# Context attention: splitting Q and K into bf16 parts inside the attention stage instead of in a stage of its own

**Profile.** How to read it: one execution, slowest core, us unless ns; L and a number is a source line. 1 busy time by engine, 2 the same in 40 slices (tenths; PEclk the granted TensorE clock), 3 DMA queues, 4 the chain that set the end, 5 groups by cost and what they waited for, 6 DMA issues and landing times. The chain is left out here.

```text
span 4368.2 us, 70531 instructions
## 1 busy us (share of the span) xinstructions
PE 3584.1 (82%) x23314; PEld 2258.8 (52%) x23314; DVE 2786.5 (64%) x8764; ACT 2200.4 (50%) x5112; POOL 1334.1 (31%) x1009
## 2 busy tenths in 40 slices
PE   4953882477999799989988998899899976975888
PEld 3731331233677377647764775577467732433455
DVE  4455658554887488658856884787488745545523
ACT  1012231133787488658865884788478722322421
POOL 0001000100665166436624661666166400000000
PEclk6555796677999899989999999999899977986889
DMA  0002400231000100000000000000000004103000
GB/s 21 0 6 57 45 15 0 44 47 32 5 4 5 28 4 5 3 28 5 4 23 9 4 5 22 9 5 5 27 4 5 4 6 70 20 7 74 17 29 10
DMA packets 132936, 77.76 MB, mean 18 GB/s; under 512 B 56010, under 2 KB 124632, under 8 KB 132572
## 3 DMA queue, kind: packets, MB, share of 16 engines
q1 hardware_dynamic: 132572, 73.21, 8.5%
HBM read 52.35 MB, written 13.64 MB: 15 GB/s over the span
## 5 line engine op out<-in xcount | busy, mean ns | idle before, releaser
L1750 PE MATMUL psum<-Wqkv,xs 128*128 128x512 f32 x1152 | 634.8, 640 | 88.9 <-DVE xs L1865 55.0
L1973 POOL TENSOR_TENSOR t<-qk,TB 128x512 f32<-128x512 f32 x384 | 569.2, 1504 | 58.3 <-ACT sqk L2000 58.3
L1923 DVE CUSTOM_DVE_ANT_0 sml<-psum,win,nrq 128x160 f32<-128x160 f32 (+1 forms) x1536 | 471.2, 362 | 179.7 <-PE psum L1774 177.1
L2052 ACT ACTIVATE el<-sml,nml 128x160 f32<-128x160 f32 (+1 forms) x1536 | 510.1, 409 | 47.2 <-DVE nml L1923 45.6
L1978 POOL TENSOR_TENSOR t<-t,t 128x1024 f32<-128x1024 f32 x192 | 458.1, 2386 | 15.1
L1178 ACT ACTIVATE PT<-psum 128x1024 f32<-128x1024 f32 (+1 forms) x256 | 245.6, 969 | 407.4 <-PE psum L1021 223.4
L1796 PEld LDWEIGHTS psum<-VV,pO 128*128 128x128 f32 x3072 | 379.2, 192 | 57.2 <-issue 37.3
L1981 POOL TENSOR_TENSOR t<-t,rt 128x512 f32<-128x512 f32 x192 | 205.7, 1071 | 659.7 <-DVE rt L1888 659.2
L1796 PE MATMUL psum<-VV,pO 128*128 128x65 f32 x3072 | 389.1, 270 | 6.6 <-ACT pO L2067 6.1
L984 PE MATMUL psum<-KS,QS 48*128 48x256 bf16 (+2 forms) x1024 | 196.1, 308 | 186.3 <-DMA KS<-qk_parts 90.2
L1774 PE MATMUL psum<-kTl,qTl 64*128 64x160 f32 (+1 forms) x3072 | 293.7, 310 | 0.0
(11 more groups left out here) (485 smaller groups left out, 6688.3 us busy)
## 6 DMA issues: line engine op xcount, KB each, us to landing
qk_parts<-parts SPq DMA_DIRECT2D x24, 512.0 KB, 2.6
QS<-qk_parts SPq DMA_DIRECT2D x384, 32.0 KB
KS<-qk_parts SPq DMA_DIRECT2D x384, 32.0 KB
Wqkv<-in_L_ffn_Wqkv_dram SPq DMA_DIRECT2D x18, 512.0 KB, 5.2
VP<-VV SPq DMA_DIRECT2D x192, 32.5 KB, 1.9
Wo<-in_L_ffn_Wo_dram SPq DMA_DIRECT2D x6, 512.0 KB, 6.1
mi<-in_mask_Bx1xSxS_ik_dram SPq DMA_DIRECT2D x1, 2048.0 KB, 8.7
WV<-in_L_ffn_expert_wv_dram SPq DMA_DIRECT2D x4, 512.0 KB
```

The costliest lines, as they stand in the source:

```text
L1750: nc.tensor.matmul(F[:, :], xs[:, u // 2 % 2, u % 2 * P:(u % 2 + 1) * P], Wqkv[:, w:w + CH], start=True, stop=True).then_inc(p_full, 1)
L1923: last = nc.vector.tensor_tensor_reduce(sm[:, c % 2, k, 0:W], SC[c % 2][:, hh, x * W:(x + 1) * W], win[:, u % 2, 0, KW - W:KW], nrq8[:, u ...
L1973: nc.gpsimd.tensor_tensor(t2[:, :, H, d * H2:(d + 1) * H2], qk[:, :, H, (1 - d) * H2:(2 - d) * H2], TB[:, u % 2, :, d * H2:(d + 1) * H2].u ...
L2052: last = nc.scalar.activation(e[:, c % 2, k, KW - W:KW], sm[:, c % 2, k, 0:W], ACT.Exp, scale=-1.0, bias=nm[:, c % 2, k:k + 1])
```

**Starting point.**

| | value |
|---|---|
| median of 3 runs | 4367.65 us |
| profiled execution, its own time | 4369.99 us |
| span of its trace | 4368.2 us, mean granted clock of TensorE 0.862 |
| PE busy | 3584.1 us (82%) |
| DVE busy | 2786.5 us (64%) |
| ACT busy | 2200.4 us (50%) |
| POOL busy | 1334.1 us (31%) |
| exponentials of the four attentions, L1178 | 256 of mean 969 ns |
| first matmuls' wait for the loads, PE L984 <- DMA KS<-qk_parts | 90.2 us in all |

**Computes.**

```python
def _L3_xattn_ref(q, k, v, mask, wq, bq, wk, bk, wv, bv, wo, bo):
    ...
    qh = _split_heads(q @ wq + bq)
    kh = _split_heads(k @ wk + bk)
    vh = _split_heads(v @ wv + bv)
    logits = jnp.einsum('bhqd,bhkd->bhqk', qh, kh) * inv_sqrt_dk
    logits = logits + mask * -1000000000.0
    attn = jax.nn.softmax(logits, axis=-1)
    out = jnp.einsum('bhqk,bhkd->bhqd', attn, vh)
    ...
    return out @ wo + bo
```

**Change tried.**

`split_parts` is gone. In `attend`, ScalarE makes the three bf16 parts of one batch (256 tokens) at a time. For batch 0 VectorE computes the rests between them, behind its memsets; for the others GpSimd does. The sync queue stores the parts of a batch (`store`) and then loads them as before; each load waits for the landing of its batch's store. The sync queue's program changes its order at the start: `place_max(0)` now stands behind `load(2)` and `store(3)`; before it stood between `load(1)` and `load(2)`. In the loop `store(n + 5)` comes behind `place_max(n + 1)`; it waits for the low parts, which ScalarE makes behind `weights(n + 1, 3)`. The parts stand in two buffers, the rests in one.

```diff
--- before.py
+++ after.py
@@ -854,45 +854,6 @@
 TWO_BF16_ONES = float(np.array([0x3F803F80], np.uint32).view(np.float32)[0])
 
 
-def split_parts(nc, C, QT, KT):
-
-    def body(hi, rest1, mid, rest2, lo, stored):
-        with ExitStack() as s:
-            sb = sbuf(nc, s)
-            parts = sb("parts", [P, 2, 3, TOK], BF16)
-            rest = sb("rest", [P, 2, TOK])
-            block = s.enter_context(nc.Block())
-
-            @block.scalar
-            def _(act):
-                for n, src in enumerate((QT, KT)):
-                    nc.scalar.activation(parts[:, n, 0, :], src[:, :], ACT.Copy).then_inc(hi, 1)
-                for n in range(2):
-                    act.wait_ge(rest1, n + 1)
-                    nc.scalar.activation(parts[:, n, 1, :], rest[:, n, :], ACT.Copy).then_inc(mid, 1)
-                for n in range(2):
-                    act.wait_ge(rest2, n + 1)
-                    nc.scalar.activation(parts[:, n, 2, :], rest[:, n, :], ACT.Copy).then_inc(lo, 1)
-
-            @block.vector
-            def _(dve):
-                for n, src in enumerate((QT, KT)):
-                    dve.wait_ge(hi, n + 1)
-                    nc.vector.tensor_tensor(rest[:, n, :], src[:, :], parts[:, n, 0, :], ALU.subtract).then_inc(rest1, 1)
-                for n in range(2):
-                    dve.wait_ge(mid, n + 1)
-                    nc.vector.tensor_tensor(rest[:, n, :], rest[:, n, :], parts[:, n, 1, :], ALU.subtract).then_inc(rest2, 1)
-
-            @block.sync
-            def _(sp):
-                for k, done in enumerate((hi, mid, lo)):
-                    for n in range(2):
-                        sp.wait_ge(done, n + 1)
-                        sp.dma_start(C.qk_parts[n, k, :, :], parts[:, n, k, :]).then_inc(stored, 16)
-                sp.wait_ge(stored, 96)
-    run_stage(nc, ["hi", "rest1", "mid", "rest2", "lo", "stored"], body)
-
-
 def value_columns(C, n, q=None):
 
     spread = C.VZ[:, n, :].rearrange("p (q r) -> p q r" if isinstance(n, int) else "p n (q r) -> p n q r", q=4)
@@ -910,7 +871,7 @@
     SETS = 2 if A.key_mask is not None else 1
     SPAN = P + S if A.causal else 2 * S
 
-    def body(stacked0, stacked1, stacked2, stacked3, ones_set, half_set, a_ready, a_max, nm_ready, nm_turned, nm_kept, m_placed, b_ready, p_ready, pv_done, inverted, o_normed, y_ready, added, own_p, own_d):
+    def body(stacked0, stacked1, stacked2, stacked3, ones_set, half_set, a_ready, a_max, nm_ready, nm_turned, nm_kept, m_placed, b_ready, p_ready, pv_done, inverted, o_normed, y_ready, added, own_p, own_d, hi, rest1, mid, rest2, lo, stored_even, stored_odd):
         stacked = (stacked0, stacked1, stacked2, stacked3)
         with ExitStack() as s:
             sb = sbuf(nc, s)
@@ -923,7 +884,11 @@
             PT = sb("PT", [P, 4, 2, 2 * S])
             ones = sb("sum_cols", [P, 56])
             rec, oT = sb("rec", [P, S]), sb("oT", [P, S])
+            parts = sb("parts", [P, 2, 2, 3, S], BF16)
+            rest = sb("rest", [P, 2, S])
             block = s.enter_context(nc.Block())
+            parts_stored = (stored_even, stored_odd)
+            source = lambda w, n: (A.QT, A.KT)[w][:, n * S:(n + 1) * S]
             bankA = C.ps[0:2]
             bankB = (C.psum[:, 2:4, :], C.psum[:, 4:6, :])
             bankO, bankT = C.ps[6], C.ps[7]
@@ -937,6 +902,7 @@
                 def load(n):
                     p = n % NP
                     parts = lambda w: C.qk_parts[w, :, :, n * S:(n + 1) * S].rearrange("k (g x d) t -> x k d g t", x=2, d=HD)
+                    sp.wait_ge(parts_stored[n % 2], 32 * (n // 2 + 1))
                     sp.wait_ge(ones_set, SETS * (p + 1))
                     sp.wait_ge(half_set, SETS * (p + 1))
                     if n >= NP:
@@ -957,15 +923,27 @@
                         rows = slice(64 * x + KR, 64 * x + KB)
                         sp.dma_start(QS[rows, n % NP, :, :], NMT[3 * NG * x:3 * NG * (x + 1), n % 2, :]).then_inc(m_placed, 16)
 
+                def store(n):
+                    sp.wait_ge(lo, 2 * n + 2)
+                    for w in range(2):
+                        sp.dma_start(C.qk_parts[w, :, :, n * S:(n + 1) * S].rearrange("k p t -> p k t"), parts[:, n % 2, w, :, :]).then_inc(parts_stored[n % 2], 16)
+
+                store(0)
                 load(0)
+                store(1)
                 load(1)
+                store(2)
+                load(2)
+                store(3)
                 place_max(0)
-                load(2)
+                store(4)
                 for n in range(B):
                     if n + 3 < B:
                         load(n + 3)
                     if n + 1 < B:
                         place_max(n + 1)
+                    if n + 5 < B:
+                        store(n + 5)
 
             @block.tensor
             def _(pe):
@@ -1089,6 +1067,13 @@
                         nc.vector.memset(QS[96:128, p, :, :].rearrange("p g n -> p (g n)").bitcast(F32), TWO_BF16_ONES).then_inc(ones_set, 1)
                     nc.vector.memset(KS[96:128, p, :, :].rearrange("p g n -> p (g n)").bitcast(F32), TWO_BF16_ONES).then_inc(ones_set, 1)
 
+                for w in range(2):
+                    dve.wait_ge(hi, w + 1)
+                    nc.vector.tensor_tensor(rest[:, w, :], source(w, 0), parts[:, 0, w, 0, :], ALU.subtract).then_inc(rest1, 1)
+                for w in range(2):
+                    dve.wait_ge(mid, w + 1)
+                    nc.vector.tensor_tensor(rest[:, w, :], rest[:, w, :], parts[:, 0, w, 1, :], ALU.subtract).then_inc(rest2, 1)
+
                 def maximum(n, i):
                     if not known(n):
                         return
@@ -1143,7 +1128,24 @@
                     nc.gpsimd.memset(KS[32:64, p, :, :].rearrange("p g n -> p (g n)").bitcast(F32), TWO_BF16_ONES).then_inc(half_set, 1)
                 pool.wait_ge(half_set, SETS * NP)
                 st = Steps(pool, own_p)
+
+                def rests(n):
+                    if not 0 < n < B:
+                        return
+                    for w in range(2):
+                        pool.wait_ge(hi, 2 * n + w + 1)
+                        pool.wait_ge(lo, 2 * n - 1 + w)
+                        nc.gpsimd.tensor_tensor(rest[:, w, :], source(w, n), parts[:, n % 2, w, 0, :], ALU.subtract).then_inc(rest1, 1)
+                    for w in range(2):
+                        pool.wait_ge(mid, 2 * n + w + 1)
+                        nc.gpsimd.tensor_tensor(rest[:, w, :], rest[:, w, :], parts[:, n % 2, w, 1, :], ALU.subtract).then_inc(rest2, 1)
+
+                pool.wait_ge(rest2, 2)
+                for n in range(1, 4):
+                    rests(n)
                 for n in range(B):
+                    if n >= 1:
+                        rests(n + 3)
                     pool.wait_ge(a_max, 16 * n + 16)
                     if n >= 1:
                         pool.wait_ge(nm_turned, n)
@@ -1177,18 +1179,48 @@
                         act.wait_ge(pv_done, i // 2 - 1)
                     nc.scalar.activation(PT[:, sl % 4, :, 0:SPAN], bankB[sl % 2][:, :, 0:SPAN], ACT.Exp, scale=A.scale).then_inc(p_ready, 1)
 
+                def split_hi(n):
+                    if not known(n):
+                        return
+                    for w in range(2):
+                        if n >= 2:
+                            act.wait_ge(parts_stored[n % 2], 32 * (n // 2))
+                            act.wait_ge(rest2, 2 * n - 2)
+                        nc.scalar.activation(parts[:, n % 2, w, 0, :], source(w, n), ACT.Copy).then_inc(hi, 1)
+
+                def split_mid(n):
+                    if not known(n):
+                        return
+                    for w in range(2):
+                        act.wait_ge(rest1, 2 * n + w + 1)
+                        nc.scalar.activation(parts[:, n % 2, w, 1, :], rest[:, w, :], ACT.Copy).then_inc(mid, 1)
+
+                def split_lo(n):
+                    if not known(n):
+                        return
+                    for w in range(2):
+                        act.wait_ge(rest2, 2 * n + w + 1)
+                        nc.scalar.activation(parts[:, n % 2, w, 2, :], rest[:, w, :], ACT.Copy).then_inc(lo, 1)
+
+                for n in range(2):
+                    split_hi(n)
+                    split_mid(n)
+                    split_lo(n)
                 for n in BATCHES:
                     keep_max(n + 1)
                     weights(n, 7)
+                    split_hi(n + 5)
                     weights(n + 1, 0)
                     weights(n + 1, 1)
+                    split_mid(n + 5)
                     weights(n + 1, 2)
                     weights(n + 1, 3)
+                    split_lo(n + 5)
                     weights(n + 1, 4)
                     weights(n + 1, 5)
                     weights(n + 1, 6)
```

(12 more changed lines are left out.)

**Outcome.** The edit cost 0.67% of the run time.

The changed kernel takes 4390.77 us (median of 9 runs, 4374.98 to 4402.22); the kernel before, in the same sessions, 4360.28 us (median of 9). The ratio is 1.0067, with a 95% interval of 1.0045 to 1.0090: slower by 30 us, or 0.7%. The profiled execution of the changed kernel took 4402.22 us, the longest of its nine; sums read from its trace can lie some us beside those of the median run.

The account below looks back on a forecast made before the run. The prediction took each attention's start as bound by latency, TensorE waiting for loads and first maxima. Net -5 us at the starts and 10 us allowed in the loop made +5 us in total, so 4373 us, range 4350 to 4402.

Parts of the forecast that it names:

- the queue's ring: Sync queue in the loop: placing, wait, store, load take 19 to 21 us against 20 to 28 a batch; 10 us allowed.
- the starts: Start of the four attentions: later first loads and maxima against split stages no longer run, -5 us net.
- the removed stages: Ahead of each attention: a split stage of 16.2 us goes, four times, saving 65 us, all on the path.
- The loss at the starts: Start of each attention: later loads and first maxima cost 12, 19, 12 and 17.5 us, 60 us in sum.
- the strongest way to a slower time: Loop of all four attentions: sync queue sets the pace, 1.5 us for each of 28 steps, 4410 us; slower outcome 0.26.
- The added work: ScalarE in the loop: six small copies a batch, 2.4 us, mostly in its gaps.

**Why the time stayed in the predicted range and one term still missed: the queue's ring was under-priced.**

**Main cause.** In the changed kernel the sync engine's queue, which issues in order, stores the parts of a later batch between two placings of maxima (the small DMAs into QS for which the second pass of a batch waits). That store waits for the low parts, which ScalarE makes only behind the fourth exponential of the batch just released, and the next load and the next placing stand behind it. With nothing changed but this store's place, one turn later, the time fell from 4390.77 to 4348.87 us: 42 us. One trace of each puts the sums over the four attentions at 988.4 and 942.3 us, so 46 us by them; below the ring is told by these sums. Without it the change is 12 us faster than before (4348.87 against 4361.32).

**The forecast as a whole.** The prediction added -5 us for the starts, net of the removed stages, and +10 us for the ring to 4367.65 us and gave 4373 us, 4350 to 4402. The direction was right and 4390.77 us lies in the range, but the change measured is +30 us and not +5. That the time is only 18 us off is in part luck: the kernel before came out at 4360.28 us in nine runs, 7 us under the three from which the sum started. Of the three outcomes, within 0.5% of before had 0.61 and slower by over 0.5% had 0.26; the ratio of 1.0067 speaks for the second, though its interval begins at 1.0045.

**The removed stages: as predicted.** Four split stages of 16.2 us were to save 65 us. From split stage to attention the traces of before show 16.2, 16.2, 16.6 and 16.2 us, together 65.2.

**The loss at the starts: near the prediction in sum, by two misses that cancel.** The prediction took 60 us back: the loads wait for the first split and store, and the first maxima stand behind three loads. With the ring taken out (the store one turn later), the attentions take 942.3 us against 883.3, so 59 us are lost, and net of the removed 65 us the gain is 6 us by the traces (5 predicted) and 12 by the medians. The parts do not fit so well, and that their sum does is luck. The load of the last attention begins at +9.7 us (10.5 predicted), but the maxima of batch 0 go out 74 us later over the four attentions, not 60 (15.6, 22.4, 18.3 and 17.9 us, where 12, 19, 12 and 17.5 were taken), and the first second-pass matmuls come 83 us later. In the prediction each store added 3 us ahead of its load, by a landing time of 2.6 us from issue. That held for the stores of batch 0; one behind a load under way kept the next load back 4.5 to 6.3 us from the end of its issue in three of the attentions: in layer 3 the store's issue ended at 3640.59 and the load began at 3646.91. The second miss is that the prediction counted all lateness of the first maxima as lost. Part of it is not, since the third load is by then done: without the ring the stretches from the first second-pass matmul to the end of the attention sum to 718.3 us, where those of before took 744.8. The kernel before, with the first maxima placed behind the third load, reached the second pass 20.6 us later in sum and still took 882.5 us instead of 883.3 in the one execution measured.

**The ring in the loop: the step that failed.** The prediction saw the ring, put it at 19 to 21 us a turn against a batch of 20 to 28 us, and allowed 10 us, in two attentions. It cost 46 us (42 by the medians). The prediction had also named the ring as the strongest way to a slower time, with 1.5 us for each of 28 steps, 42 us in all; that came true nearly in size, in three attentions of the four. (Its 4410 us for this leaves out its own gain of 5 us; with it the sum is 4405.) By the traces of the changed kernel and of the one with the store a turn later, whole attentions:

| us | layer 1 | layer 2 | layer 3 | last |
|---|---|---|---|---|
| changed | 255.5 | 252.7 | 263.1 | 217.2 |
| store one turn later | 238.5 | 236.0 | 260.9 | 206.9 |
| cost of the ring | 17.0 | 16.6 | 2.2 | 10.3 |

Two numbers were off. From placing to store it takes 13.6 us in layers 1 and 3, 12.7 in layer 2 and about 10.5 us in the last attention, where 10 us was taken for all; a turn of the ring, while stores are left, is 23 to 25 us in layer 1, 22 to 24 us in layer 2 and 19 to 21 us in the last. And the batch it was compared with was read from the first turns of an attention. In layer 1 of the kernel before the turns take 22.4, 28.0, 23.4, 21.8, 20.6 and 20.6 us: TensorE's granted clock is 0.76 in the second of them, then 0.85, 0.92 and 1.00, and the queue works off two loads ahead of the second placing. The placings of the third to the sixth batch there, whose distances are 23.4, 21.8 and 20.6 us:

```profile
505.19 1.49 SPq L958 DMA_DIRECT2D QS<-NMT  x2
...
528.59 1.48 SPq L958 DMA_DIRECT2D QS<-NMT  x2
...
550.40 1.47 SPq L958 DMA_DIRECT2D QS<-NMT  x2
...
570.97 1.48 SPq L958 DMA_DIRECT2D QS<-NMT  x2
```

Undisturbed, a batch takes 20.6 us in layer 1, 20.3 in layer 2 and 18 to 19 in the last attention, all shorter than the ring. Layer 3 shows the same from the other side: its batch, with three mask matmuls, takes 25.5 us, longer than the ring (23.5 us from a placing at 3701.57 to the end of the load at 3725.10), and there the ring costs 2 us.

```profile
3701.57 1.48 SPq L924 DMA_DIRECT2D QS<-NMT  x2
3715.16 0.93 SPq L929 DMA_DIRECT2D qk_parts<-parts  x2
...
3727.03 1.51 SPq L924 DMA_DIRECT2D QS<-NMT  x2
```

A further cost was in no term of the prediction: in the ring a placing goes out right behind a load of 24 DMAs. In layer 1 the queue issued the placings at most 0.8 us after their maxima were copied, but the second pass followed 5.6, 5.6, 7.2 and 7.2 us after the issue, against 3.9 us without the ring. So there the late landing is the larger part of the wait. In layer 2 and the last attention the queue itself was late by 1.4 to 3.5 us a turn.

**The clock beside the ring.** Windows of about one batch in layer 1 (columns: window, length, busy us and count of PE, PEld, DVE, ACT, POOL, then granted clock, DMA share, GB/s), the changed kernel:

```profile
501.00:525.00 24.00, 20.15 (x215) 8.37 (x215) 14.22 (x68) 10.09 (x16) 4.02 (x10) 0.93 0.36 51
```

and the one with the store a turn later:

```profile
503.00:523.00 20.00, 18.34 (x211) 8.14 (x204) 13.72 (x66) 9.66 (x14) 4.02 (x10) 1.00 0.44 62
```

Beside the waits the granted clock is 0.93, a mix of the levels of 1.2 and 2.4 GHz, and a batch's matmuls take 20.15 us instead of 18.34. Without them it is 1.00, the upper level. But the two do not go together everywhere: in the changed kernel the two turns behind the last waits of this attention (574 to 618 us) had 0.92 and 0.85, and in layer 2 both kernels had 0.83 in the late turns. From the first second-pass matmul of the four attentions to their ends PE was busy 618.7 us in the changed kernel and 605.6 us with the store a turn later, 8 of these 13 us in layer 1. The waits for placed maxima are 79.9 us against 44.0. So the longer waits (36 us) are most of the 46, and up to 13 us go with the lower clock; that the ring is what lowers it is likely, but these are single executions and it was not shown apart. The Trainium skill, "TensorE: Matmul & The Clock Gate", part 1 ("What's actually happening"), says that "the default state is throttled, and activity releases the throttle"; the two windows agree, with 0.93 beside the waits and 1.00 without them, while the 0.92 and 0.85 of the turns behind the waits show that a turn without a wait is not always at the upper level.

**The added work: no cost seen, as predicted.** Six copies a batch on ScalarE take 0.40 to 0.42 us each (2.4 us a batch, as estimated), four subtractions on GpSimd 0.67 us each. With them and without the ring the stretches from the first second-pass matmul to the end of the attention sum to 718.3 us. In the kernel before, with the same order of first placing and third load, they sum to 723.4 us.

**What stays open.** Of the 65 us saved, 59 are still lost by the traces with the ring gone, behind the late first load. Placing the first maxima ahead of the third load makes TensorE start 38 us earlier in sum, but the attentions are only 2.5 us shorter in sum (939.8 against 942.3 us), since the waits move to the third load and the second maxima; the medians, 4344.31 and 4348.87 us, do not tell the two orders apart. Whether more could be had from stores far enough ahead of their loads, or from subtractions ahead of VectorE's memsets, was not tried.

**What to carry to other kernels.**

A queue that issues in order joins everything it carries: a wait put in for data whose load is not due for another 25 us (the store at 491.30 in layer 1, its load at 516.72) still holds back the small transfer behind it on which the next batch hangs. Before adding a step to such a queue, write its whole turn as a ring with the time of each wait, and compare it with the batch time of the late, undisturbed turns, not with that of the first ones or a mean. If the ring is within a few us of it, move the step to a place where its data has been ready for long; here one line's place was worth 42 us.

**What the runs showed of the hardware.**

- A DMA's landing depends on what its queue has ahead of it. The stores had a median of 2.6 us from issue to landing by the page and up to 6.8 us; in layer 3 the load that waits for a store issued behind 24 loads began more than 6 us after it (3640.59 to 3646.91). In the same attention the placed maxima of batch 0, issued from 3671.44 right behind a load and a store, released TensorE at 3678.14, 6.7 us later; in the kernel before, with no load right ahead of them, it took 3.1 us (3653.97 to 3657.07).
- The wait for a semaphore stands in the issuing engine and not in the transfer: the sync queue stood 213.9 us in the store's wait, and placings whose data was ready stood behind it (in layer 2, maxima copied by 914.75 were placed from 918.25 on). The Trainium skill, "DMA: Bandwidth & Descriptors", section "Anatomy of one DMA — SWDGE (gpsimd) path", says that "any semaphore wait happens on the issuing sequencer before dispatch"; this trace agrees for the DMAs of the sync engine: the placing held back in this way was issued 0.05 us after the load's last DMA (501.80 to 501.85), while its data had been copied by 501.07.
- A later start of TensorE's second pass is not a later end: 20.6 us in sum at the first second-pass matmul became -0.8 us at the end of the attentions, in the one execution of the kernel before with its first maxima placed behind the third load.
